# Squaring the sets' deviations on ScalarE, and signing the second attention layer's weights earlier on GpSimd

## The edit

Four edits. In the three `centred` rounds one ScalarE activation squares the deviations straight out of bank 7 in place of VectorE's copy and product; in the last image of each attention layer ScalarE does it ahead of the scan inputs of image 2, which used to follow those of images 0 and 1 directly. In layer 2's first image the matmul that sums the variances stands two relu products later in TensorE's queue. GpSimd's signing of layer 2's weights, and with it the sums behind it, no longer waits for the outputs of layer 0's images.

```diff
@@ TensorE, image()
                     relu_products(5, 8)
-                    if first and l == 2:
-                        group_variances(l, 1)
                     relu_products(8, 9)
                     if last:
                         group_variances(l + 1, 0)
-                    relu_products(9, min(12, before_turns))
+                    relu_products(9, 10)
+                    if first and l == 2:
+                        group_variances(l, 1)
+                    relu_products(10, min(12, before_turns))
@@ ScalarE, image()
                     if last:
-                        scan_inputs(l + 1, 0, range(N - 1), 1)
+                        scan_inputs(l + 1, 0, range(N - 2), 1)
+                        squared_deviations(l + 1, 1)
+                        scan_inputs(l + 1, 0, (N - 2,), 1)
...
+            def squared_deviations(l, r):
+                s = norm[l]
+                c0, c1 = norm_rounds(l)[r]
+                act.wait_ge(s.dev, 1)
+                nc.scalar.activation(dev2[:, c0:c1], bank[7][:, 0:(c1 - c0) * SETS].rearrange("p (c s) -> p c s", s=SETS),
+                                     ACT.Square).then_inc(s.vadd, 1)
@@ ScalarE, start
             act.wait_ge(s_small, 32)
+            squared_deviations(0, 0)
             attention(0, B12_0, B3_0)
@@ VectorE, set_variances()
-                    deviations = bank[7][:, 0:(c1 - c0) * SETS].rearrange("p (c s) -> p c s", s=SETS)
-                    dve.wait_ge(s.dev, 1)
-                    link(nc.vector.tensor_copy(dev[:, c0:c1], deviations))
-                    nc.vector.tensor_tensor(dev2[:, c0:c1], dev[:, c0:c1], dev[:, c0:c1], ALU.mult).then_inc(s.vadd, 1)
                     dve.wait_ge(s.mean, r + 1)
@@ GpSimd, signed_weights()
                     for k in range(K):
-                        pool.wait_ge(att[0].x_done, 1 if done is s_signed12 else K * (1 + k // 2) + 1)
                         nc.gpsimd.tensor_tensor(w[:, k], w[:, k], sign[:, 0:1].to_broadcast([P, w.shape[2]]), ALU.mult)\
                             .then_inc(done, 1)
```

## The program it belongs to

```python
def attention(x, w1, b1, w2, b2, w3, b3, alpha):       # layers 0 and 2
    xf = x.reshape(n, c, hw)
    e1 = relu(einsum('dc,ncp->ndp', w1, xf) + b1)
    e2 = relu(einsum('dc,ncp->ndp', w2, xf) + b2)
    assembly = relu(einsum('oc,ncp->nop', w3, xf) + b3)
    attn = softmax(einsum('ndi,ndj->nij', e1, e2))
    return alpha * einsum('ncj,nij->nci', xf, attn) + assembly

def step(prev, x_i):                                   # layers 1 and 3
    y = einsum('oc,nch->noh', Wc, prev) + b
    return act(y) + x_i

def _gn(v, G=32, eps=1e-5):
    m, s = mean(v, per group), var(v, per group)
    return (v - m) / sqrt(s + eps)

x = x + attention(_gn(x), ...)     # layer 0
x = x + prelu_scan(_gn(x), ...)    # layer 1
x = x + attention(_gn(x), ...)     # layer 2
x = x + relu_scan(_gn(x), ...)     # layer 3
```

## Baseline

| what | value |
| --- | --- |
| time, median of 3 runs | 250.05 us (250.04 to 250.06) |
| the profiled execution's own time | 250.12 us |
| its span in the profile | 248.3 us |
| TensorE busy, matmuls | 242.5 us, 98% of the span |
| VectorE, ScalarE, GpSimd busy | 173.8, 100.1, 107.9 us |
| chain that ended last, by engine | PE 91%, DVE 3%, DMA 2%, POOL 1%, ACT 1% |
| copy and square of the deviations in that chain, last norm of layer 1 (L924, L925) | 0.18 and 0.17 us |
| granted TensorE clock, mean | 0.999 |

### Profiler output for the unedited kernel

One profiled execution on the slowest core, in us unless ns is written; L12 is line 12 of the kernel. 1 busy time (PEld: TensorE's weight loads), 2 busy tenths in 40 slices (PEclk: granted clock), 3 DMA queues, 4 the chain that ended last, 5 costly groups with the idle time before them and its releaser, 6 DMA issues.

```text
span 248.3 us, 11081 instructions
## 1 busy us (share of the span) xinstructions
PE 242.5 (98%) x4482; PEld 215.1 (87%) x4484; DVE 173.8 (70%) x659; ACT 100.1 (40%) x237; POOL 107.9 (43%) x154
## 2 busy tenths in 40 slices
PE   8999999999999999999999999999999999999995
PEld 2678787877699999999997887877877999999995
DVE  2699576997767777777788865689776555555553
ACT  2046676423964344443445395943366000000000
POOL 0556903195357656677633434000243523333432
PEclk9999999999999999999999999999999999999999
DMA  6999200000000000000000000000000000012212
GB/s 198 405 375 424 82 1 0 0 3 0 0 8 0 0 0 0 0 0 0 0 4 0 0 0 4 0 0 0 3 1 0 5 0 0 0 42 69 79 63 85
DMA packets 5200, 11.49 MB, mean 46 GB/s; under 512 B 832, under 2 KB 3264, under 8 KB 4672
## 3 DMA queue, kind: packets, MB, share of 16 engines
q1 hardware_dynamic: 4752, 10.73, 11.6%
q10 hardware_dynamic: 432, 0.56, 0.7%
HBM read 9.19 MB, written 2.10 MB: 45 GB/s over the span
## 4 chain that ended last, share of the span: by engine, by line
PE 91%; DVE 3%; DMA 2%; POOL 1%; issue 1%; ACT 1%; SPq 0%; POOLq 0%; DVEq 0%
PE banks L634 45%; PE banks L459 11%; PE banks L424 10%; PE banks L483 10%; PE banks L436 6%; PE banks L444 2%; DMA gavg<-in_gavg 2%; PE banks L367 2%; PE banks L452 1%; POOL rstd L1296 1%; PE banks L603 1%; DVE dev L940 1%; PE banks L391 1%; PE banks L402 0%; DVE dev L937 0%
## 5 line engine op out<-in xcount | busy, mean ns | idle before, releaser
L634 PE MATMUL banks<-state,wc 128*64 128x64 f32 x3712 | 110.4, 223 | 0.4 <-DVE state L1162 0.3
L634 PEld LDWEIGHTS banks<-state,wc 128*64 128x64 f32 x3712 | 110.0, 138 | 0.6 <-issue 0.4
L1149 DVE SCALAR_TENSOR_TENSOR state<-banks,negb,inb 128x64 f32<-128x64 f32 x116 | 29.3, 281 | 24.2 <-PE banks L634 24.1
L1296 POOL TENSOR_TENSOR rstd<-gvar,mhalf 128x2 f32<-128x2 f32 (+3 forms) x13 | 15.8, 1223 | 58.6 <-DVE gvar L952 54.9
L1155 DVE SCALAR_TENSOR_TENSOR sloped<-banks,par,share 128x64 f32<-128x64 f32 x120 | 30.7, 281 | 13.6 <-PE banks L634 12.5
L424 PE MATMUL banks<-xn,w 128*128 128x256 f32 x128 | 31.1, 387 | 0.0
L459 PE MATMUL banks<-probT,xT 128*128 128x256 f32 x128 | 29.6, 380 | 0.0
L459 PEld LDWEIGHTS banks<-probT,xT 128*128 128x128 f32 x128 | 24.2, 190 | 3.1
L424 PEld LDWEIGHTS banks<-xn,w 128*128 128x128 f32 x128 | 23.3, 191 | 3.5 <-issue 1.0
L813 ACT COPY banks<-inb 128x256 f32 (+1 forms) x28 | 10.6, 377 | 30.4 <-DVE state L1165 28.0
L1373 POOL TENSOR_TENSOR share<-share,bent 128x256 f32<-128x256 f32 x29 | 17.8, 612 | 5.5 <-ACT share L814 3.1
(11 more groups left out here) (136 smaller groups left out, 318.4 us busy)
## 6 DMA issues: line engine op xcount, KB each, us to landing
w<-in_w SPq DMA_DIRECT2D x2, 1024.0 KB, 12.6
xT<-in_xT SPq DMA_DIRECT2D x4, 512.0 KB, 12.5
wc<-in_wc SPq DMA_DIRECT2D x2, 1024.0 KB, 17.5
result<-xh SPq DMA_DIRECT2D x15, 128.0 KB, 1.8
x<-in_x SPq DMA_DIRECT2D x3, 512.0 KB, 9.0
x<-in_x SPq DMA_DIRECT2D x1, 256.0 KB, 4.2
x<-in_x ACTq DMA_DIRECT2D x1, 256.0 KB, 4.4
w<-in_w ACTq DMA_DIRECT2D x1, 256.0 KB, 5.0
```

Source lines behind the costliest of these rows:

```text
L634: mm = nc.tensor.matmul(bank[K * h + m][c:c + TILE, 0:COLS], wc[l][:, k, m * P + c:m * P + c + TILE], inb[:, 0, k] if zeroth else state[:, ...
L1149: nc.vector.scalar_tensor_tensor(new_state(q, h, k), like_new(q, product(k, h)), negb[:, k:k + 1], like_new(q, inb[:, t, k]), ALU.max, ALU ...
L1296: nc.gpsimd.tensor_tensor(rstd[:, c:c + width], gvar[:, c:c + width], mhalf[:, c:c + width], ALU.pow).then_inc(s.rstd, 1)
```

## Measured

New time over old: 1.0087, so slower.

The changed kernel takes 252.49 us (median of 6 runs, 252.26 us the lowest) against 250.28 us for the kernel before, measured with it (median of 6 runs): a ratio of 1.0087, 95% interval 1.0072 to 1.0102. It is slower by 2.2 us; forecast were 249.3 us and a range that ended at 250.6 us.

What follows compares the result with a forecast made beforehand. The prediction took TensorE to bound the kernel almost everywhere. From 250.05 us it took gains of 1.6 us and added 0.9 us for the middle images, giving 249.35 us; it predicted 249.3 us, between 248.3 and 250.6 us.

Steps and rivals of the forecast that it cites:

- the price of the middle images: Layer 0's middle images: VectorE's operations between SBUF tiles wait for GpSimd's moved work; TensorE loses 0 to 1.8 us, taken as 0.9.
- three groups of VectorE's operations: Layer 0's middle images: groups ahead of the addition at 35.80 us, each expected to wait 0 to 0.6 us for GpSimd.
- The addition that releases ScalarE's branches: VectorE's addition at 35.80 us in layer 0's middle images, said to release the scores at 39.46 us with hardly any slack.
- the square of 1.20 us in layer 0's last image: VectorE's operation at 54.80 us on the norm's path, cited as slowed by GpSimd's weight sums; 0.2 us in layer 2.
- the way named as the strongest to a slower kernel: Middle images: each group waits for a whole GpSimd operation, scores come 2.6 us later, time 251.0 us; slower had chance 0.18.
- Layer 0's last image: First relu products to output products, 9.07 us against layer 2's 7.99: 1.1 us expected back with GpSimd's weight work gone.
- The later variance sum in layer 2's first image: Two products of 0.22 us each fill TensorE's 0.51 us wait for VectorE before the variance sum: 0.35 us gained.
- The squares on ScalarE: Three centred norms: one ScalarE operation of some 0.25 us replaces copy and product; 0.05 us gained each, 0.15 in all.

## Looking back

### Why the prediction was wrong

**The main cause.** GpSimd's signs and sums of the second attention layer's weights (products by a sign, then four sums), moved into the middle images of layer 0, held up VectorE's operations between SBUF tiles there, and with them TensorE. This cost 4.0 us between the scores (TensorE's L444) of image 1 and those of image 2 (15.63 us instead of 11.63); the largest gain elsewhere was 1.09 us. With only GpSimd's two waits taken out of the kernel before, it took 253.23 us (ratio 1.0121); with only those waits put back into the change, 249.33 us (ratio 0.9966).

**The step that failed** is the price of the middle images: three groups of VectorE's operations were to wait 0 to 0.6 us each for GpSimd, and TensorE to lose 0.9 us. It lost 4.0 us. The addition that releases ScalarE's branches, and through them the scores, was rightly named. The size was not right. Four pairs of operations stood ahead of the addition under GpSimd's work, not three groups, and no row stood behind 0.6 us: the square of 1.20 us in layer 0's last image, 0.2 us in layer 2, is a wait of 1.0 us for one operation. The prediction let each group wait once, as if a pair of operations passed together. The runs show turns: while GpSimd's operations follow one another, VectorE gets through one operation for each of them, the second of a pair as well as the first. Four pairs that take 0.73 to 0.88 us undisturbed took 1.46 to 2.66 us, 5.51 us more in all. Of that 1.27 us fell into a time in which VectorE had stood idle, ahead of the third pair, and the addition came 4.0 us late.

A second path was not named at all: TensorE waited 2.28 us for VectorE's copy of the turned softmax of image 1, and then 1.45 us for the branches. With one of the four pairs, two shifted inputs, moved behind the addition the wait of 1.45 us was gone, but that of 2.28 us stayed, and 2.55 us were lost between the scores. In the change TensorE had lost 4.07 us by the end of the middle images. Even the way named as the strongest to a slower kernel, scores 2.6 us late and 251.0 us, let a group wait only once; and three waits for a whole operation of 1.02 to 1.27 us would be 3.1 to 3.8 us, not 2.6.

That it is turns, and not the amount of work, was shown by cutting GpSimd's products and sums of 512 columns into four of 128: the signs grew from 5.80 to 8.10 us, but the pairs lost only 0.70 us, the scores 0.27 us, and the kernel took 249.36 us (ratio 0.9955). A wait between the signing products did not help (253.10 us), as VectorE had its turn after each product already. The Trainium skill, "SBUF — State Buffer", section "SBUF: two separate sides", says that VectorE and GpSimd share a pair of ports as an exclusive lock, held for the whole instruction, and that it concerns VectorE's operations in a two-port mode or with two SBUF inputs. The traces agree: VectorE's operations with a scalar or with two tensors between SBUF tiles waited (pairs of 0.73 and 0.88 us took up to 2.66 us), while a copy (0.41 us) and an addition (0.68 us) that read a bank kept their length under GpSimd's work. So did the statistics of an image (0.43 us), which read one SBUF tile and write another, under a sign of 512 columns in the kernel before.

**The gains came out near the forecast in sum, in part by luck.** Layer 0's last image: forecast 1.1 us, measured 1.09 (9.07 to 7.98 us). The later variance sum in layer 2's first image: forecast 0.35 us; from the first narrow products to the output products the stretch went from 10.96 to 10.59 us, so 0.37 us was gained, but 0.22 us went back at once, as the output products then took 3.67 instead of 3.45 us. Their weight loads now wait for VectorE's copy of the turned softmax (timeline; in brackets the idle time before and its releaser):

```profile
144.70 3.32 PEld L459 LDWEIGHTS banks<-probT,xT 128*128 128x128 f32 x16 [0.35 <-DVE probT L1019]
```

The squares on ScalarE: forecast 0.15 us for three norms. In the norm of layer 1 the timeline of the change shows the square, the mean and the group's variance:

```profile
68.35 0.18 ACT L804 ACTIVATE dev<-banks 128x8 f32<-128x8 f32 x1 [0.45 <-PE banks L403]
...
68.57 0.17 DVE L935 TENSOR_REDUCE gmean<-banks 128x4 f32<-128x8 f32 x1 [0.72 <-PE banks L380]
...
69.15 0.17 DVE L960 TENSOR_REDUCE gvar<-banks 128x4 f32<-128x8 f32 x1
```

One activation of 0.18 us (0.25 in the forecast) replaces a copy of 0.17 and a product of 0.17 us, yet the variance comes only 0.05 us earlier after the last output products (2.49 us instead of 2.54): the mean's matmul ends hardly sooner than the two operations did. The stretch from there to the scan as a whole became 0.35 us shorter, in layer 3 0.05 us, and in layer 0's norm, from the centring products to the first narrow products, 0.02 us (3.16 instead of 3.18). Most of the 0.35 us appears at VectorE's first operation of the scan, which begins 1.24 us after the start of GpSimd's last operation of the norm instead of 1.60 us. With the waits put back into the change it is 1.24 us too, and with only the waits taken out of the kernel before 1.60, so it comes from the other edits and not from GpSimd's move; by which path stays open.

Forecast were gains of 1.6 us, and 1.67 us came; but the variance sum gave 0.16 us (14.42 to 14.26 us with the output products) where 0.35 was forecast, and the norm of layer 1 gave 0.35 us, mostly not by the path forecast, where 0.05 was. The sum: 4.07 lost, 1.09, 0.16, 0.35, 0.05 and 0.02 gained, and 0.29 us gained outside these stretches: 2.1 us, as the spans say (248.3 and 250.4 us).

### What to carry to other kernels

Before work moves to GpSimd's idle time, count VectorE's operations that stand in that stretch ahead of something TensorE waits for and that take a tensor and a scalar, or two tensors, between SBUF tiles. Charge each of them, not each group, the time of one GpSimd operation in place of its own: here 1.05 us instead of 0.32 beside products of 512 columns, 0.41 us beside products of 128. If the work must lie there, cut it into short operations: here that turned a loss of 0.8% into a gain of 0.45%, although GpSimd's own work grew. That gain is not clear of the 0.34% with the waits put back and the work left where it was (intervals 0.9939 to 0.9970 and 0.9954 to 0.9978), so it is not shown that the move itself paid. A wait removed from an idle engine is a scheduling change for its neighbours.

### What the runs showed of the hardware

Turns are not always taken. In the execution profiled first (256.37 us) one operation of VectorE, 0.17 us long by itself, waited through eight of GpSimd's products in a row; timeline:

```profile
29.26 6.24 DVE L995 TENSOR_SCALAR nmx<-mx 128x2 f32<-128x2 f32 x1
...
29.99 5.48 POOL L1425 TENSOR_TENSOR w<-w,sign 128x128 f32<-128x128 f32 x8
...
39.74 1.12 PE L452 MATMUL banks<-ident,prob 128*128 128x128 f32 x4 [6.32 <-DVE prob L1002]
```

The eight products took 5.48 us there, against 5.80 us where VectorE got in between. The second profile of the same kernel shows 0.81 us for this operation; what decides between the two was not found out. TensorE stood for 6.32 us, and its granted clock fell from the upper of its levels (2.4 GHz) to the lower (1.2 GHz) while it stood; from 43 to 44 us it was at the upper again. Stretches of that execution (us; busy time of PE, PEld, DVE, ACT, POOL with instructions; granted clock; DMA share, GB/s):

```profile
34.00:35.00 1.00, 0.00 (x0) 0.00 (x0) 1.00 (x1) 0.00 (x0) 1.00 (x2) 1.00 0.00 0
36.00:37.00 1.00, 0.00 (x0) 0.00 (x0) 1.00 (x1) 1.00 (x5) 0.93 (x1) 0.50 0.00 0
41.00:42.00 1.00, 1.00 (x4) 0.74 (x3) 1.00 (x4) 1.00 (x3) 0.00 (x0) 0.50 0.02 8
43.00:44.00 1.00, 1.00 (x6) 0.89 (x5) 0.42 (x2) 0.00 (x0) 0.00 (x0) 1.00 0.00 0
```

The transposes and block products that followed the wait took 3.86 us (1.12 and 2.74 us on the chain) instead of 2.17 us in the kernel before, most of it at the lower level. A wait of VectorE can thus cost TensorE a second time, here 1.69 us.
